# Four-head key masks, 64x64 score tiles, and the latents' rope split between two engines

### What is the reference?

```python
# stage 1: 16 heads attend to the roped latents of the batch
kv_rope = kv_c * cos[None] + _rotate_half(kv_c) * sin[None]       # [16, 1601, 64]
scores = einsum('bhsr,bhlr->bhsl', q_r, k_r)
attn = softmax(scores); ctx_c = einsum('bhsl,bld->bhsd', attn, kv_rope)
# stage 2 (a0): causal self-attention, 16 heads of 16; all heads share v, so probs are summed over heads
probs = softmax((scores + mask) * SCALE); out = einsum('bhqk,bkd->bqd', probs, v)
# stage 4 (x1): causal attention to the first 64 latents, keys and values expanded from 64 columns
out = einsum('bhqk,bhkd->bhqd', softmax(scores), v)
```

### What was edited?

In stage 1 the latents come from memory twice as wide (a row and its swapped halves), beside a table that holds cosine and sine, so that GpSimd makes both products of a half batch in one operation, into one of two scratch buffers; VectorE adds them one unit later, behind its maxima, and in odd units takes the first quotient behind the first split instead of ahead of it. In a0 and x1 a head's rows are masked within 64 partitions: `kblk` has 4 copies for each chunk, made by one operation per copy for 8 batches (three on VectorE, one on GpSimd), and a score tile contracts 64 rows. In a0 GpSimd, behind its normalisation, also sums the heads by halving, and VectorE adds the last two. In x1 the keys are projected first, the latent values are projected behind the first scores and copied by ScalarE and VectorE, two columns of ones in `vblk` give the sums of the exponentials, and normalisation moves to VectorE behind the values; ScalarE copies oT.

```diff
+    def products(pool, b, u):
         k0, k1 = PIECES[u]
...
-        pool.tensor_tensor(ta, raw[:, k0:k1, :], c, ALU.mult).then_inc(s_prod, 1)
-        pool.tensor_tensor(tb[:, :, 0:H], raw[:, k0:k1, H:DC], s[:, :, 0:H], ALU.mult).then_inc(s_prod, 1)
-        pool.tensor_tensor(tb[:, :, H:DC], raw[:, k0:k1, 0:H], s[:, :, H:DC], ALU.mult).then_inc(s_prod, 1)
-        pool.wait_ge(s_prod, (b * 2 + u) * 3 + 3)
-        pool.tensor_tensor(KV[bk % 4][:, k0:k1, :], ta, tb, ALU.add).then_inc(s_rope, 1)
-        pool.wait_ge(s_rope, b * 2 + u + 1)
+        if not (isinstance(b, int) and b == 0):
+            pool.wait_ge(s_rope, b * 2 + u - 1)
+        pool.tensor_tensor(rope_t[u][:, :, :], raw[:, k0:k1, :], table[:, k0:k1, :], ALU.mult).then_inc(s_prod, 1)
+    def sums(eng, b, bk, u):
+        k0, k1 = PIECES[u]
+        eng.wait_ge(s_prod, b * 2 + u + 1)
+        eng.tensor_tensor(KV[bk % 4][:, k0:k1, :], rope_t[u][:, :, 0:DC], rope_t[u][:, :, DC:2 * DC],
+                          ALU.add).then_inc(s_rope, 1)
...
                         if not (last and qt == QB - 1):
                             maxima(u + 1, 4, 16)
+                        b = (qt - 1) // 2
+                        if not (first and qt == 0) and not (last and b >= BODY - 2):
+                            sums(dve, i * BODY + b + 2, b + 2, (qt - 1) % 2)
...
-                        if done:
+                        if done and not qt % 2:
                             quotient(*done, (0,))
                         if todo:
                             misc(R0 + 2 * u, *todo[0], psM)
+                        if done and qt % 2:
+                            quotient(*done, (0,))
...
-        kblk = sb("kblk", [P, HC, BATCH, HPC, SEQ])
+        HPR = HPC // 2
+        kblk = sb("kblk", [P, HC, BATCH, HPR, SEQ])
...
+        def spread_keys(eng, blk, c, a):
+            return eng.tensor_scalar(kblk[:, c, 8 * blk:8 * blk + 8, a, :],
+                                     kT[:, c, blk * BLK:(blk + 1) * BLK].rearrange("p (b s) -> p b s", s=SEQ),
+                                     headmask[:, a:a + 1], None, ALU.mult)
...
 (GpSimd)
                 for blk in range(2):
-                    pool.wait_ge(s_pe, (0 if shared else 4) + 2 * (blk + 1))
-                    for b in range(8 * blk + 1, 8 * blk + 8, 2):
-                        for c in range(HC):
-                            last = pool.tensor_tensor(
-                                kblk[:, c, b, :, :],
-                                kT[:, c, b * SEQ:(b + 1) * SEQ].unsqueeze(1).broadcast_to([P, HPC, SEQ]),
-                                headmask[:, :].unsqueeze(2).broadcast_to([P, HPC, SEQ]), ALU.mult)
-                        last.then_inc(s_kbp, 1)
-                for T in range(TILES):
+                    for c in range(HC):
+                        pool.wait_ge(s_pe, 2 * blk + c + 1)
+                        last = spread_keys(pool, blk, c, HPR - 1)
+                    last.then_inc(s_kbp, 1)
+                for T in range(TILES if shared else 0):
                     pool.wait_ge(s_rs, T + 1)
...
+                    for half in (8, 4, 2):
+                        last = pool.tensor_tensor(e[:, 0:half, :], e[:, 0:half, :], e[:, half:2 * half, :], ALU.add)
...
 (TensorE)
-                        for bb in range(2):
-                            b = 2 * T + bb
-                            last = pe.matmul(psS[T % 2][c][64 * bb:64 * bb + 64, :],
-                                             qT[:, c, b * SEQ:(b + 1) * SEQ],
-                                             kblk[:, c, b, :, :].rearrange("p h k -> p (h k)"),
-                                             start=False, stop=True)
+                        for j in range(2):
+                            rows, cols = slice(64 * j, 64 * j + 64), slice(c * HPR * SEQ, (c + 1) * HPR * SEQ)
+                            for bb in range(2):
+                                b = 2 * T + bb
+                                last = pe.matmul(psS[T % 2][j][64 * bb:64 * bb + 64, cols],
+                                                 qT[rows, c, b * SEQ:(b + 1) * SEQ],
+                                                 kblk[rows, c, b, :, :].rearrange("p h k -> p (h k)"),
+                                                 start=False, stop=(c == HC - 1))
...
                 scores(0)
+                if not shared:
+                    latent_values()
...
 (VectorE)
+                    for c in range(HC):
+                        dve.wait_ge(s_pe, 2 * blk + c + 1)
+                        for a in range(HPR - 1):
+                            last = spread_keys(dve, blk, c, a)
+                    last.then_inc(s_kb, 1)
...
+                if not shared:
+                    differences(0)
+                    dve.wait_ge(s_z, 2)
+                    for g in range(NV):
+                        dve.wait_ge(s_p, 8 + g + 1)
+                        dve.tensor_copy(*latent_rows(g, 1)).then_inc(s_vd, 1)
...
-        raw = s1("raw", [P, KT, DC])
+        raw = s1("raw", [P, KT, 2 * DC])
```

More of the change, by code:

```diff
@@ L180, with make_rope @@
 PIECES = ((0, 6), (6, KT))
-def make_rope(nc, sems, ctx, raw, s_raw, cosN, sinN, KV):
-    rope_t = ctx.enter_context(nc.sbuf_tensor("rope_t", [P, 2, 7, DC], F32))
+def make_rope(nc, sems, ctx, raw, s_raw, table, KV):
+    rope_t = [ctx.enter_context(nc.sbuf_tensor(f"rope_t{u}", [P, k1 - k0, 2 * DC], F32)) for u, (k0, k1) in enumerate(PIECES)]
     s_rope = sems("rope")
     s_prod = sems("rope_products")
-    H = DC // 2
-    def piece(pool, b, bk, u):
+    def products(pool, b, u):
         k0, k1 = PIECES[u]
-        n = k1 - k0
         if u == 0:
             pool.wait_ge(s_raw, 32 * b + 32)
-        ta, tb = rope_t[:, 0, 0:n, :], rope_t[:, 1, 0:n, :]
-        c, s = cosN[:, k0:k1, :], sinN[:, k0:k1, :]
-        pool.tensor_tensor(ta, raw[:, k0:k1, :], c, ALU.mult).then_inc(s_prod, 1)
-        pool.tensor_tensor(tb[:, :, 0:H], raw[:, k0:k1, H:DC], s[:, :, 0:H], ALU.mult).then_inc(s_prod, 1)
-        pool.tensor_tensor(tb[:, :, H:DC], raw[:, k0:k1, 0:H], s[:, :, H:DC], ALU.mult).then_inc(s_prod, 1)
-        pool.wait_ge(s_prod, (b * 2 + u) * 3 + 3)
-        pool.tensor_tensor(KV[bk % 4][:, k0:k1, :], ta, tb, ALU.add).then_inc(s_rope, 1)
-        pool.wait_ge(s_rope, b * 2 + u + 1)
-    return piece, s_rope
+        if not (isinstance(b, int) and b == 0):
[6 more added lines that the diff above has]
+                          ALU.add).then_inc(s_rope, 1)
+    return products, sums, s_prod, s_rope
 def latent_weight_buffers(nc, ctx):
@@ L218, in latent_weight_buffers, with latent_weights @@
     }
-def latent_weights(nc, sems, ident, M, V, w, s_w, src, raw, s_raw, rope, s_rope):
+def latent_weights(nc, sems, ident, M, V, w, s_w, src, raw, s_raw, products, sums, s_rope):
     with ExitStack() as ctx:
@@ L339, in _, with latent_attention @@
                     for u in range(len(PIECES)):
-                        rope(pool, b, b, u)
-def latent_attention(nc, sems, X, xnT, ident, M, V, src, raw, s_raw, KV, rope, s_rope):
+                        products(pool, b, u)
+                        sums(pool, b, b, u)
+def latent_attention(nc, sems, X, xnT, ident, M, V, src, raw, s_raw, KV, products, sums, s_prod, s_rope):
     with ExitStack() as ctx:
@@ L525, in turn @@
                     for k in range(n):
-                        sp.wait_ge(s_rope, (i * BODY + k + 2) * 2)
+                        sp.wait_ge(s_prod, (i * BODY + k + 2) * 2)
                         load_latents(sp, src, raw, s_raw, i * BODY + k + 2)
@@ L555, in turn @@
                         if b < ropes:
-                            rope(pool, i * BODY + b + 2, b + 2, qt % 2)
+                            products(pool, i * BODY + b + 2, qt % 2)
                 turn(0, BODY)
@@ L743, in turn @@
                 def turn(i, last):
+                    first = isinstance(i, int) and i == 0
                     for qt in range(QB):
@@ L808, in head_attention @@
         kT = sb("kT", [P, HC, TOK])
-        kblk = sb("kblk", [P, HC, BATCH, HPC, SEQ])
-        headmask = sb("headmask", [P, HPC])
+        HPR = HPC // 2
+        kblk = sb("kblk", [P, HC, BATCH, HPR, SEQ])
+        headmask = sb("headmask", [P, HPR])
         identb = sb("identb", [P, P], BF16)
@@ L821, in head_attention @@
         else:
-            vblk = sb("vblk", [P, BATCH, PAIRS, 2, DH])
+            VW = 2 * DH + 2
+            vblk = sb("vblk", [P, BATCH, PAIRS, VW])
+            rsx = sb("rsx", [P, PAIRS, 2])
             AT = sb("AT", [P, PAIRS, P])
@@ L832, in head_attention, with latent_rows @@
         s_a, s_ae, s_b, s_be, s_o, s_oe, s_f, s_fe = (sem(n) for n in ("a", "ae", "b", "be", "o", "oe", "f", "fe"))
-        s_D2 = sem("D2")
+        s_D2, s_vd, s_vz = sem("D2"), sem("vd"), sem("vz")
         NV = TILES if shared else BATCH // 2
+        def latent_rows(g, half):
+            rows = slice(64 * half, 64 * half + 64)
+            return (vblk[rows, 2 * g:2 * g + 2, :, half * DH:(half + 1) * DH],
```

(213 more changed lines are left out.)

### What does the profiler show before the change?

How to read it: one execution, slowest core, us unless ns; L and a number is a source line. 1 busy time by engine, 2 the same in 40 slices (tenths; PEclk the granted TensorE clock), 3 DMA queues, 4 the chain that set the end, 5 groups by cost and what they waited for, 6 DMA issues and landing times. The chain is left out here.

```text
span 1530.4 us, 21226 instructions
## 1 busy us (share of the span) xinstructions
PE 1327.5 (87%) x7128; PEld 980.8 (64%) x7128; DVE 914.2 (60%) x1674; ACT 705.5 (46%) x1322; POOL 920.6 (60%) x628
## 2 busy tenths in 40 slices
PE   6699999999999999977559999987647389999998
PEld 6477777766777777663236788873333257888886
DVE  4677777776777777517974233346868973333333
ACT  1477777666766676502124333333325243333333
POOL 2199999999999999925322555536400126455553
PEclk8699999999999999989878999998888689999999
DMA  8000000000000000000012334310000015343341
GB/s 264 11 1 13 17 16 12 12 12 13 12 12 12 12 12 1 1 1 28 1 32 61 105 112 120 105 43 25 1 29 0 0 51 136 105 120 103 113 116 60
DMA packets 48606, 72.62 MB, mean 47 GB/s; under 512 B 29500, under 2 KB 31804, under 8 KB 48096
## 3 DMA queue, kind: packets, MB, share of 16 engines
q1 hardware_dynamic: 48512, 71.42, 16.4%
HBM read 70.02 MB, written 1.38 MB: 47 GB/s over the span
## 5 line engine op out<-in xcount | busy, mean ns | idle before, releaser
L712 DVE TENSOR_REDUCE la_nm<-la_psS 128x1 f32<-128x400 f32 (+1 forms) x512 | 287.9, 574 | 74.8 <-PE la_psS L466 50.3
L543 POOL TENSOR_TENSOR la_PS<-la_PS,la_PT 128x1024 f32<-128x1024 f32 x128 | 303.2, 2369 | 14.5 <-POOL la_PS L543 0.5
L651 ACT ACTIVATE la_PT<-la_psE 128x512 f32<-128x512 f32 x384 | 228.3, 600 | 170.7 <-PE la_psE L490 155.8
L1276 POOL TENSOR_TENSOR f_hlo<-f_h,f_hhi 128x512 fp32r<-128x512 f32 x116 | 150.5, 1299 | 236.6 <-ACT f_hhi L1462 236.6
L1610 DVE TENSOR_TENSOR f_t<-f_psU,f_cw 128x512 f32<-128x512 f32 x104 | 72.0, 692 | 283.2 <-PE f_psU L1336 283.2
L466 PE MATMUL la_psS<-la_KThi,la_Q 128*128 128x400 f32 (+1 forms) x512 | 178.4, 371 | 22.7 <-DVE la_Q L703 20.9
L1462 ACT ACTIVATE f_hhi<-f_h 128x512 fp32r<-128x512 f32 x116 | 73.3, 632 | 257.7 <-DVE f_h L1614 240.2
L502 PE MATMUL la_psV<-la_PT,KV 128*64 128x256 f32 x1536 | 184.5, 383 | 0.0
L489 PE MATMUL la_psE<-la_Q,la_KThi 128*128 128x512 f32 (+1 forms) x416 | 168.8, 406 | 2.3 <-issue 2.3
L490 PE MATMUL la_psE<-la_Qm,la_KTlo 128*128 128x512 f32 (+1 forms) x416 | 165.7, 398 | 0.0
L502 PEld LDWEIGHTS la_psV<-la_PT,KV 128*64 128x64 f32 x1536 | 104.8, 137 | 62.6 <-issue 16.0
(11 more groups left out here) (328 smaller groups left out, 2583.2 us busy)
## 6 DMA issues: line engine op xcount, KB each, us to landing
f_Wraw<-in_f_stream SPq DMA_DIRECT2D x58, 384.0 KB, 4.4
f_cw<-f_combine SPq DMA_DIRECT2D x86, 256.0 KB, 3.9
raw<-in_ctx SPq DMA_DIRECT2D x16, 384.0 KB
lw_wq<-in_wq SPq DMA_DIRECT2D x1, 2048.0 KB, 18.1
lw_wo<-in_woT SPq DMA_DIRECT2D x1, 2048.0 KB, 22.2
f_cw<-f_combine SPq DMA_DIRECT2D x4, 448.0 KB, 3.8
lw_wkcq<-in_wkcqT SPq DMA_DIRECT2D x1, 1536.0 KB, 12.8
f_cw<-f_combine SPq DMA_DIRECT2D x4, 384.0 KB, 3.5
```

Of the source, the lines that this page charges most:

```text
L543: pool.tensor_tensor(s[:, 1:3, :], s[:, 1:3, :] if n else t[:, 0:2, :], t[:, 2 + 2 * n:4 + 2 * n, :], ALU.add).then_inc(s_add, 1)
L651: act.activation(weights_of(qt, kt), psE[kt % 3][0:rows(kt), :], ACT.Exp).then_inc(s_ex, 1)
L712: dve.tensor_reduce(nm[:, k, c:c + 1], psS[c % 2][:, 0:min(b, KEYS) - a], AX.X, ALU.max).then_inc(s_mx, 1)
L1276: pool.tensor_tensor(hlo[blk][:, :], h[blk][:, :], hhi[blk][:, :].bitcast(F32), ALU.subtract).then_inc(s_hlo, 1)
```

### How fast was the old version?

| | us |
|---|---|
| time, median of 3 runs (lowest to highest) | 1531.91 (1528.19 to 1532.52) |
| the profiled execution, its span | 1532.07, 1530.4 |
| busy: PE, DVE, ACT, POOL | 1327.5, 914.2, 705.5, 920.6 |
| latent loop's reductions on DVE (L712, x512) | 287.9 |
| latent loop's additions on POOL (L543, x160) | 379.4 |

### What was predicted before the run?

It took VectorE's key spreading to delay a0's and x1's first maxima, and TensorE to be nearly always busy in the latent loop. Savings of 11 + 18 + 4 = 33 us took 1531.9 to 1499; expected 1498, 8 in 10 within 1474 to 1512.

### Did it help?

The kernel now needs 1.7% more time.

The changed kernel takes 1556.68 us (median of 4, 1555.18 to 1558.20) where the kernel before took 1530.47 in the same runs: ratio 1.0172, 95% interval 1.0152 to 1.0192. It is slower by 26 us, and the forecast was faster by 33.

The account below looks back on a forecast made before the run.

Parts of the forecast that it names:

- The step that failed: Latent loop, even units: transposes of a batch wait for VectorE's addition of some 0.55 us, estimated at 0.3 us each.
- the term of 5 us lost: Latent loop: the even units' transposes waiting for an addition behind the maxima, 0.3 us each, 5 us lost in all.
- The way to the other side: Latent loop: VectorE's addition waits for GpSimd's products, 1.2 us in each of 30 units; near 1539 us; slower had chance 0.03.
- The query split: Latent loop, odd units: first quotient behind the split cuts TensorE's 15.0 us of waits, about 10 us back.
- a0: Stage a0: key spreading falls from 23.3 to about 7 us, so the first maximum comes 11 us earlier.
- The steps behind it, taken as even: a0's pipeline behind the first maximum: VectorE sheds a reduction, the chain through GpSimd's additions grows; no net change.
- x1: Stage x1: 15 us from earlier keys and shorter spreading, copies of latent values counted in, plus 3 us from steps avoiding GpSimd.
- The sum without the addition on VectorE: Whole kernel: the forecast total of 11 + 18 + 4 = 33 us saved, 1531.9 becoming 1499 us.

### Why was the prediction wrong?

**Main cause: VectorE's addition of the rope's two products is held until the GpSimd operation under way ends, and in every second unit TensorE's transposes wait for it.** The addition takes 2.41 us beside GpSimd's additions of 2.4 us and 0.59 us when those are narrowed to 16 columns. With the addition alone put back on GpSimd, the kernel takes 1498.86 us in place of 1556.68: this one move costs 58 us, all of it in stage 1 (which ends at 739.36 us with it and at 681.46 without), and turns a gain of 2.5% into a loss of 1.7%. The Trainium skill says the like in "SBUF — State Buffer", section "Who interferes with whom": a VectorE instruction with two SBUF inputs contends with a GpSimd instruction that reads SBUF, and whoever comes second waits for the whole instruction. The trace agrees: the addition ended 0.48 us behind the end of the GpSimd operation that had begun 0.43 us before it.

**The step that failed: the addition was taken to run unheld beside GpSimd.** The prediction gave it 0.55 us and the transposes behind it a wait of 0.3 us in each K unit (a unit in which TensorE transposes a roped batch), 5 us lost in all; no row was named for either. An addition that is not held does take 0.59 us. But held it took 2.41, and the 14 K intervals (from a unit's last maximum to the next unit's, over the transposes) grew from 242.5 to 297.9 us in sum: the term of 5 us lost measured 55.4.

A row to go by stood in the profile before: the old key spreading on VectorE, which reads two tiles while GpSimd does the same work, took 23.30 us for 16 operations of 512 columns, 1.46 us each, though its inputs also were read with repeats. With GpSimd idle an addition of two tiles took 2.29 us for 2048 columns, a quarter of which is 0.57 us:

```profile
1140.39 2.29 DVE L117 TENSOR_TENSOR X<-X,ln_xn 128x2048 f32<-128x2048 f32 x1
```

In the latent loop GpSimd was busy for 536 of the 580 us from 60 to 640, mostly in additions of 2.4 us, so the held case was the one to expect. A K interval grew by 4.6 us in the median (17.19 to 21.82):

- 1.2 us come from the place behind the maxima, even with an addition of 0.59 us (18.36 us with GpSimd's sums narrowed), four times the 0.3 us that were estimated;
- the other 3.5 us come from the hold: TensorE waits longer (2.7 against 1.0 us), and behind 9 of the 14 waits its granted clock fell. In the changed kernel the interval behind the addition at 239.52 us took 20.22 us with a granted clock of 1.00 from 242 to 252 us; the one behind the addition at 199.06 us took 21.92 us with 0.61 from 202 to 206 us. The waits are alike (2.8 and 2.9 us), so the lower clock is worth about 1.7 us where it comes. The two stretches (us; busy us and count of PE, PEld, DVE, ACT, POOL; granted clock of TensorE; DMA share, GB/s):

```profile
202.00:206.00 4.00, 4.00 (x24) 2.63 (x24) 1.70 (x3) 3.54 (x8) 3.86 (x2) 0.61 0.00 0
...
242.00:246.00 4.00, 3.99 (x33) 2.89 (x33) 1.74 (x3) 3.22 (x7) 3.92 (x2) 1.00 0.00 0
```

**The way to the other side was named, with another mechanism.** The forecast's route to a slower kernel was an addition that waits for GpSimd's products and holds up every unit by 1.2 us, 36 us in all. What happened is near it in size, 44.95 us in stage 1, but by luck: the products were there at least 5 us before each addition. It is the operation itself that is held, and that costs time only in K units. In Q units, in which TensorE makes queries, VectorE would have waited 2.3 us for ScalarE anyway: with only those additions left on VectorE, held at 2.33 us, the kernel takes 1498.99 us.

**The query split: right.** Taking the first quotient behind the split of the queries was to give 10 us back; the 14 intervals over Q units fell from 274.9 to 263.7 us in sum, 11.2 us, and TensorE's wait for the split from 15.0 to 3.1 us.

**a0: right.** The forecast was 11 us to the first maximum, by shorter key spreading, and 11.3 were measured. The steps behind it, taken as even, keep their period (6.45 us before, 6.41 after), and 2.2 us are lost around them; 9.1 us remain.

**x1: mis-sized.** The forecast was 18 us: 15 up to the second tile, with the copies of latent values counted in, and 3 in later steps; 7.7 were measured. The first maximum did come 16.4 us earlier, and the steps from the second maximum to the eighth are 3.1 us shorter (29.45 us against 32.51). But the second maximum gains only 4.0 us where 15 were counted. The latent values now run on TensorE between the first tile's scores and the second's, where before they ran while VectorE and GpSimd still spread keys. And behind a wait of 2.4 us for ScalarE 48 of their 64 products ran at a granted clock of 0.50 and took 10.51 us; the same 48 took 6.11 us before, at 1.00. This is read from the trace; no run moved the latent values.

**The sum without the addition on VectorE: right by luck.** With the addition back on GpSimd the kernel takes 1498.86 us, against the 1499 that was added up. But of the 33 us, stage 1 gives 12.95 where 4 were forecast (the 5 us of loss were a part of those 4), a0 and x1 give 14.4 where 29 were forecast, and some 5 us come from stages that the change does not touch, which no run explains.

### What carries over to other kernels?

Before an operation moves to VectorE, ask what GpSimd will be doing at that moment: the addition of two SBUF tiles here ended 0.4 to 0.5 us behind the GpSimd addition that it met, so it cost what was left of that one and 0.4 to 0.5 us more, not its own 0.59 us. Then look at which wait it feeds: the same held addition cost nothing where its engine would have idled, and 4 us on average where TensorE's next instruction needed it. A stop of TensorE can have a second price in the clock behind it: the clock fell behind 9 of 14 stops here, and where it did an interval took about 1.7 us more.

### What did the runs show of the hardware?

- A two-input SBUF addition of 384 to 448 columns on VectorE took 0.59 us where the GpSimd operation beside it was cut to 0.25 us, and 2.41 us beside one that adds 1024 columns in 2.4 us. In 27 of 28 cases it ended 0.41 to 0.49 us behind the end of the GpSimd operation that had begun before it; the one that began with its GpSimd operation took 0.55 us, and GpSimd's took 2.79.
- Stops of TensorE of nearly equal length (2.8 and 2.9 us) in one loop were followed by the full clock in one pass and by a mean of 0.61 over 4 us in another.
- TensorE's granted clock stayed at 0.50 for 10.6 us of 64-row, 64-column products that its records show as busy throughout.
